# Tile table pieces moved between batches and engines, constant products on TensorE, and one wait moved to a transfer

### What is the reference?

```python
attn_out = _mha(x, ...)                                  # 16 heads of 8
x = _layernorm(x + attn_out, ln1_g, ln1_b)
gp = softmax(xt @ w_group + b_group); g_idx = argmax(gp)  # 4 groups
ep = softmax(einsum('td,gde->tge', xt, w_expert) + b_expert)
flat_e = g_idx * 2 + argmax(ep of g_idx)                  # 8 experts
h = relu(xt @ w1[e] + b1[e]); y = h @ w2[e] + b2[e]
x = _layernorm(x + y * (g_prob * e_prob), ln2_g, ln2_b)
return x_in + x
```

### Which lines change?

The first table's pieces run at other places: the compare at the end of turn 26, the count of full tiles and two small operations around turn 27, the sums in turn 28, and the ends and rows at the end of turn 29. The seven operations on the taken tiles move from VectorE (turn 29) to GpSimd, behind the loop. TensorE runs 5, 2, 3 and 3 products of constants in turns -1, 0, 1 and 2; nobody reads them. For the first scatter of each group and for each output, the order of waits is changed so that the last wait is one of the transfer itself and not of an instruction of its own (`passed`).

```diff
@@ -383,6 +383,7 @@
         HALF = TOK // 2
         LEAD = 2
         FLOW = range(-LEAD, B + 1)
+        GAPS = {-1: 5, 0: 2, 1: 3, 2: 3}
 
         def group(u, back):
 
@@ -695,9 +696,15 @@
                 if b + 1 < GB:
                     row_id(p, b + 1)
                 if b == 0:
-                    pool.wait_ge(S("route_chain"), p * ROUTE + SLOT_LINK)
-                    pool.wait_ge(S("row_x1"), p + 1).then_inc(S("passed"), 1)
-                pool.wait_ge(S("row_ids"), p * GB + b + 1)
+                    pool.wait_ge(S("row_ids"), p * GB + 1)
+                    if p == G - 1:
+                        pool.wait_ge(S("row_x1"), p + 1).then_inc(S("passed"), 1)
+                        pool.wait_ge(S("route_chain"), p * ROUTE + SLOT_LINK)
+                    else:
+                        pool.wait_ge(S("route_chain"), p * ROUTE + SLOT_LINK).then_inc(S("passed"), 1)
+                        pool.wait_ge(S("row_x1"), p + 1)
+                else:
+                    pool.wait_ge(S("row_ids"), p * GB + b + 1)
                 pool.indirect_dma_start(sorted_rows, bass.IndirectOffsetOnAxis(ap=slot_i[:, p % 2, b:b + 1], axis=0),
                                         rows[:, p % 2, b, :], None, bounds_check=DUMMY - 1, oob_is_err=False)\
                     .then_inc(S(f"scattered{p % 2}"), 16)
@@ -771,8 +778,28 @@
                 if u == B - 3:
                     scatter(norm - 1, 3)
 
+            def taken_ends():
+
+                pool.wait_ge(S("table_ready"), 2)
+                pool.memset(upto_first[:, 0:1], 0.0).then_inc(S("taken_chain"), 1)
+                pool.memset(taken[:, EXPERTS:EXPERTS + 1], 0.0).then_inc(S("taken_chain"), 1)
+                pool.tensor_scalar(upto_first[:, 1:EXPERTS + 1], cum[:, :], float(FIRST), None, ALU.min)\
+                    .then_inc(S("taken_chain"), 1)
+                pool.wait_ge(S("taken_chain"), 3)
+                pool.tensor_tensor(taken[:, 0:EXPERTS], upto_first[:, 1:EXPERTS + 1], upto_first[:, 0:EXPERTS],
+                                   ALU.subtract).then_inc(S("taken_chain"), 1)
+                pool.wait_ge(S("taken_chain"), 4)
+                pool.tensor_tensor(turn[:, :], taken[:, 1:EXPERTS + 1], taken[:, 0:EXPERTS], ALU.subtract)\
+                    .then_inc(S("taken_chain"), 1)
+                pool.wait_ge(S("taken_chain"), 5)
+                pool.tensor_scalar(turn[:, :], turn[:, :], float(N), float(REGION), ALU.mult, ALU.add)\
+                    .then_inc(S("taken_chain"), 1)
+                pool.tensor_scalar(t_base[:, :], C("tile")[:, 0:LATER], taken[:, 0:1], float(N), ALU.add, ALU.mult)\
+                    .then_inc(S("taken_chain"), 1)
+
             def rest(k):
                 if k == 1:
+                    taken_ends()
                     norm1_power(G - 1)
                 if k == 2:
                     pool.wait_ge(S("in_rows0"), 16 * G // 2)
@@ -789,8 +816,8 @@
                 rest(k)
                 t = k - LAST
                 if t >= 0:
-                    pool.wait_ge(S(f"in_tile{t % RING}"), turn_of(t, RING))
-                    pool.wait_ge(S("fin_ready"), t + 1).then_inc(S("passed"), 1)
+                    pool.wait_ge(S(f"in_tile{t % RING}"), turn_of(t, RING)).then_inc(S("passed"), 1)
+                    pool.wait_ge(S("fin_ready"), t + 1)
                     number = tile_s[:, t % RING, 2 * D + 1:2 * D + 2].bitcast(I32)
                     pool.indirect_dma_start(out, bass.IndirectOffsetOnAxis(ap=number, axis=0),
                                             fin[:, t % OUTS, :], None, bounds_check=TOK - 1, oob_is_err=False)\
@@ -1251,6 +1278,12 @@
                     pe.wait_ge(S("ex_ready"), 3 * u + 2)
                     gate_folds()
 
+            def fill(u):
+
+                room = HB if u < GB else Y0
+                for _ in range(GAPS.get(u, 0)):
+                    pe.matmul(room[:, 0:D], C("before"), C("ones"), start=True, stop=True)
+
             rounds(pe, step)
             pe.wait_ge(S("halves_ready"), 4)
             for u in FLOW:
@@ -1279,6 +1312,9 @@
                     pe.wait_ge(S("ex_ready"), 3 * u + 2)
                 if batch(u - 4):
                     residual(u - 4)
+                if u == -1:
+                    pe.wait_ge(msg_evac, STEPS + 1)
+                fill(u)
                 if batch(u + LEAD):
                     pe.wait_ge(S("tops_ready"), 2 * (u + LEAD) + 1)
                 if batch(u - 1):
@@ -1776,9 +1812,12 @@
             wide = lambda ap: ap.unsqueeze(2).broadcast_to([128, EXPERTS, 32])
             upto = C("upto").rearrange("p (a b) -> p a b", a=EXPERTS)
 
+            def tile_sums():
+
+                then(dve.tensor_tensor(ntu[:, :, :], upto, row8(nt[:, :], EXPERTS), ALU.mult))
+
             def tile_ends(n):
 
-                then(dve.tensor_tensor(ntu[:, :, :], upto, row8(nt[:, :], EXPERTS), ALU.mult))
                 then(dve.tensor_reduce(cum[:, :], ntu[:, :, :], AX_X, ALU.add))
                 then(dve.tensor_tensor(behind[:, 0:n, :], C("tile")[:, 0:n].unsqueeze(2).broadcast_to([128, n, EXPERTS]),
                                        row8(cum[:, :], n), ALU.is_ge))
@@ -1799,37 +1838,20 @@
                 dve.wait_ge(S("rank_mm"), COUNTED)
                 then(dve.tensor_scalar(spare[:, :], Y1[:, GT // 2:GT // 2 + EXPERTS], float(1 - N), None, ALU.add))
 
-            def first_full():
-
-                then(dve.tensor_tensor(full[:, :, :], C("start").unsqueeze(1).broadcast_to([128, EXPERTS, 32]),
-                                       wide(spare[:, :]), ALU.is_lt))
-                then(dve.tensor_reduce(nt[:, :], full[:, :, :], AX_X, ALU.add))
-                then(dve.tensor_scalar(hop[:, :], nt[:, :], float(-N), float(REGION), ALU.mult, ALU.add))
-                then(dve.tensor_scalar(t_base[:, 0:FIRST], C("tile")[:, 0:FIRST], float(N), None, ALU.mult))
-
-            def first_ends():
-
-                dve.wait_ge(S("st_mm"), 2 * (B - GB))
-                tile_ends(FIRST)
-
-            def first_rows():
-
-                tile_rows(0, FIRST)
-
-            def first_taken():
-
-                dve.wait_ge(S("table_ready"), 2)
-                then(dve.memset(upto_first[:, 0:1], 0.0))
-                then(dve.tensor_scalar(upto_first[:, 1:EXPERTS + 1], cum[:, :], float(FIRST), None, ALU.min))
-                then(dve.memset(taken[:, EXPERTS:EXPERTS + 1], 0.0))
-                then(dve.tensor_tensor(taken[:, 0:EXPERTS], upto_first[:, 1:EXPERTS + 1], upto_first[:, 0:EXPERTS],
-                                       ALU.subtract))
-                then(dve.tensor_tensor(turn[:, :], taken[:, 1:EXPERTS + 1], taken[:, 0:EXPERTS], ALU.subtract))
-                then(dve.tensor_scalar(turn[:, :], turn[:, :], float(N), float(REGION), ALU.mult, ALU.add))
-                then(dve.tensor_scalar(t_base[:, :], C("tile")[:, 0:LATER], taken[:, 0:1], float(N), ALU.add, ALU.mult))
+            def first_full(part):
+
+                if part == 0:
+                    then(dve.tensor_tensor(full[:, :, :], C("start").unsqueeze(1).broadcast_to([128, EXPERTS, 32]),
+                                           wide(spare[:, :]), ALU.is_lt))
+                elif part == 1:
+                    then(dve.tensor_reduce(nt[:, :], full[:, :, :], AX_X, ALU.add))
+                else:
+                    then(dve.tensor_scalar(hop[:, :], nt[:, :], float(-N), float(REGION), ALU.mult, ALU.add))
+                    then(dve.tensor_scalar(t_base[:, 0:FIRST], C("tile")[:, 0:FIRST], float(N), None, ALU.mult))
 
             def last_full():
 
+                dve.wait_ge(S("taken_chain"), 7)
                 then(dve.tensor_scalar(cnt[:, :], Y1[:, GT // 2:GT // 2 + EXPERTS], (N - 1) / 2, 1.0 / N, ALU.add, ALU.mult))
                 then(dve.tensor_scalar(spare[:, :], cnt[:, :], WHOLE, None, ALU.add))
                 then(dve.scalar_tensor_tensor(nt[:, :], spare[:, :], WHOLE, taken[:, 0:EXPERTS], ALU.subtract, ALU.subtract))
@@ -1861,6 +1883,11 @@
                         if norm == COUNTED - 1:
                             first_counts()
                         route(norm, range(12, 13))
+                    if u == B - GB - 1:
+                        first_full(1)
+                    if u == B - GB:
+                        dve.wait_ge(S("st_mm"), 2 * (B - GB))
+                        tile_sums()
                     if batch(u - 2):
                         normalise(u - 2)
                 if batch(u - 4):
@@ -1874,17 +1901,17 @@
                     route(norm, range(0, 6))
                 if b == 1 and normed:
                     route(norm, range(6, 12))
-                if u == B - 3:
-                    first_taken()
                 if b == 2 and normed:
                     route(norm, range(13, ROUTE))
                 if b == 3 and whole:
                     norm1_variance(done)
+                if u == B - GB - 2:
+                    first_full(0)
                 if u == B - GB - 1:
-                    first_full()
```

(7 more changed lines are left out.)

### What does the profiler show before the change?

One profiled execution on the slowest core, in us unless ns is written; L12 is line 12 of the kernel. 1 busy time (PEld: TensorE's weight loads), 2 busy tenths in 40 slices (PEclk: granted clock), 3 DMA queues, 4 the chain that ended last, 5 costly groups with the idle time before them and its releaser, 6 DMA issues. The chain is left out here.

```text
span 531.3 us, 14967 instructions
## 1 busy us (share of the span) xinstructions
PE 482.1 (91%) x4945; PEld 331.7 (62%) x4945; DVE 425.7 (80%) x1190; ACT 380.8 (72%) x1151; POOL 272.5 (51%) x462
## 2 busy tenths in 40 slices
PE   5998889999999999999978999999999878789990
PEld 3765556667776767766534565656565545689990
DVE  2489988888888888999864568888888887898992
ACT  3567688888887888777844767768687754678990
POOL 0485763332222223303623445678788756577774
PEclk9999999999999999999998999999999998989996
DMA  8800799999999200040420000001104113525530
GB/s 345 336 1 2 230 296 300 290 295 283 307 297 301 69 0 0 22 138 1 163 76 2 3 1 2 12 23 51 43 33 182 41 51 100 144 86 146 150 108 10
DMA packets 49955, 65.65 MB, mean 124 GB/s; under 512 B 2509, under 2 KB 45522, under 8 KB 48736
## 3 DMA queue, kind: packets, MB, share of 16 engines
q1 hardware_dynamic: 47104, 58.42, 37.7%
q0 software_dynamic: 2784, 6.37, 3.4%
HBM read 21.04 MB, written 44.19 MB: 123 GB/s over the span
## 5 line engine op out<-in xcount | busy, mean ns | idle before, releaser
L1605 DVE TENSOR_REDUCE nm<-SC 128x8 f32<-128x1024 f32 x64 | 75.4, 1219 | 30.1 <-PE SC L1099 29.4
L2120 ACT ACTIVATE room_p<-ST 128x512 f32<-128x512 f32 (+1 forms) x96 | 64.1, 739 | 37.5 <-PE ST L1118 37.5
L1501 DVE TENSOR_REDUCE room_w<-SC 128x512 f32<-128x2048 f32 x32 | 73.0, 2281 | 1.0 <-PE SC L928 1.0
L600 POOL TENSOR_TENSOR spread<-parts,units 128x48 bf16<-128x48 bf16 x32 | 8.8, 275 | 124.5 <-DVE parts L1476 124.5
L2027 ACT ACTIVATE room_w<-room_w,shift 128x128 f32<-128x128 f32 x128 | 49.7, 390 | 19.4 <-DVE shift L1510 19.4
L2018 ACT ACTIVATE room_w<-ST,cv 128x128 f32<-128x128 f32 x128 | 36.4, 365 | 18.4 <-PE ST L943 18.4
L795 POOL DMA_INDIRECT out<-room_v x39 | 38.2, 981 | 12.5 <-issue 8.2
L701 POOL DMA_INDIRECT sorted_rows<-room_w,slot_i x32 | 33.4, 1042 | 17.7 <-issue 9.3
L943 PEld LDWEIGHTS ST<-room_w 128*128 128x128 f32 x256 | 33.1, 191 | 14.2 <-issue 13.0
L1112 PE MATMUL ST<-room_v,room_w 32*128 32x512 f32 x256 | 37.3, 651 | 4.8 <-DVE room_w L1629 1.9
L2036 ACT ACTIVATE room_w<-room_w,inv 128x128 f32<-128x128 f32 x128 | 41.0, 407 | 0.1
(11 more groups left out here) (302 smaller groups left out, 1330.7 us busy)
## 6 DMA issues: line engine op xcount, KB each, us to landing
sorted_rows<-w SPq DMA_DIRECT2D x8, 4290.0 KB, 38.2
room_v<-sorted_rows SPq DMA_DIRECT2D x39, 130.0 KB
x_t<-xT SPq DMA_DIRECT2D x2, 1024.0 KB, 8.3
ctx_t<-adj SPq DMA_DIRECT2D x1, 2048.0 KB, 16.9
biased_rows<-room_w SPq DMA_DIRECT2D x2, 1024.0 KB, 4.3
room_w<-biased_rows SPq DMA_DIRECT2D x8, 256.0 KB
room_w<-mask SPq DMA_DIRECT2D x1, 1536.0 KB, 19.8
w<-weights SPq DMA_DIRECT2D x1, 1356.0 KB, 8.9
```

The costliest lines, as they stand in the source:

```text
L1501: dve.tensor_reduce(logit[:, :, :], SC[:, :, :].rearrange("p b (i m) -> p b m i", i=TYPES), AX_X, ALU.max)\
L1605: dve.tensor_reduce(nm[:, v % 2, 2 * PER_R * pair:2 * PER_R * (pair + 1)], SC[:, 2 * pair:2 * pair + 2, :].rearrange("p r (i n) -> p (r i) ...
L2120: act.activation(ex[:, v % 2, first:last, :], ST[:, first:last, :], ACT.Exp)\
```

### How fast was the old version?

| | |
|---|---|
| median of 3 runs | 533.03 us (532.96 to 533.29) |
| the profiled execution | 533.24 us, span 531.3 us |
| mean granted clock of TensorE | 0.981 |
| busy over the span | PE 91%, DVE 80%, ACT 72%, POOL 51% |
| one 128x128 f32 product (mean of line 943) | 0.276 us |
| DVE, end of turn 27: full tiles and ends (L1804 to L1785) | 428.08 to 430.5 us |
| DVE, end of turn 28: rows of the table (L1789 to L1794) | 435.62 to 436.6 us |
| DVE, turn 29: taken tiles (L1822 to L1829) | 441.35 to 444.4 us |
| POOL idle ahead of the last L677, at 459.04 us | 3.65 us |

### What did the forecast say?

TensorE paces attention from batch 1 to 28, then VectorE's table work, at the end GpSimd's row transfers; 1.4 + 2.0 + 1.0 + 1.0 = 5.4 us saved takes 533.0 to 527.6 us, between 525.0 and 530.8.

### What happened to the run time?

New time over old: 0.9959, so close to no change.

The changed kernel took 530.51 us, median of 7 runs (529.90 to 531.84), beside 533.17 us for the kernel before in as many (532.71 to 535.21). The ratio is 0.9959, with a 95% interval from 0.9939 to 0.9979: faster by 0.2 to 0.6%. By the medians that is 2.7 us, half of the 5.4 us forecast; by the ratio it is 2.2 us. The profiled execution (530.51 us) has a span of 528.6 us, where the one of before had 531.3 us.

What follows compares the result with a forecast made beforehand.

Steps and rivals of the forecast that it cites:

- third term: TensorE's 1.92 us wait at batch 30: 3.1 us of taken tiles leave VectorE, 2.0 us of table come; saves 1.0 us.
- The clock behind turn 30: Behind TensorE's wait at batch 30: of 1.7 us clock loss, 1.0 us counted as saved with the shorter wait.
- The constant products at batches -1 to 2: TensorE's clock at batch 1 holds, 1.7 us, less 0.3 us overrun at batches 1 and 2: saves 1.4 us.
- The table's pieces in turns 26 to 28: TensorE's 1.34 and 0.71 us waits for row maxima: spread pieces mostly fit VectorE's own waits; saves 2.0 us.
- The waits at the transfers: At scatters and outputs: moving the last wait to the transfer should save next to nothing, and not for each tile.
- That the end follows GpSimd's chain: From group 6's scatters to the last output GpSimd paces; the end moves by as much as those scatters move.
- The late table as a rival: Products overrun without holding the clock; table some 4 us later delays tile loads: 535 us; chance of slower 0.07.

### Why was the prediction right in direction and twice too large: its third term failed?

**The direction and the range were right.** 533.0 us was to become 527.6 us, between 525.0 and 530.8 us. It became 530.5 us, at the upper edge. The gain of 2.7 us (ratio 0.9959, 0.9939 to 0.9979) is half of what was forecast; only 0.3 us kept it inside the range.

**The main cause of the shortfall.** The forecast let the end of the first tile table come to turn 29 at 2.0 us, the sum of what its operations took at their old places, where GpSimd ran indirect transfers and small operations beside them, but no product. At the new place GpSimd runs the two 128x512 row products of group 5, 1.3 us each. Two table operations on 13 elements were held until these ended: 1.63 and 1.24 us where 0.17 us is usual, 2.5 us in all. TensorE's wait in turn 30 was to shrink by 1.0 us, from 1.92 us; it grew to 3.13 us. This is shown by a run, not only read: with GpSimd's row products held back until the table was done, the two took 0.17 us each, the wait was 0.60 us, and the ratio went from 0.9959 to 0.9912, 2.5 us less (2.3 us by the medians), where 2.7 us was missing.

**The step that failed.** It is the third term of the sum, on the wait of TensorE that VectorE's turns 29 and 30 cause (the product at 445.43 us before, in TensorE's own turn 31): saved 1.0 us, and 1.0 us of clock behind it. Measured: 1.2 us lost by the start of these products (3.81 us in hand one turn earlier, 2.62 us then), and no clock gained. The forecast counted 4.4 us there without the clock. Two slips lie in it.
- The taken tiles' 3.1 us on VectorE was read as work. One operation of it, on 26 elements, had 1.86 us; its neighbours on 8 had 0.17 us. Eighteen elements more don't cost 1.7 us. With GpSimd's products held back in the kernel before, it took 0.24 us, the wait of 1.92 us in turn 30 fell to 0.44 us, and the kernel took 532.3 us (0.9975, 0.9958 to 0.9993). What left turn 29 was thus some 1.4 us of work and a hold of 1.6 us; what came was 2.0 us of work and, from the same two products, 2.5 us of hold.
- The price of an operation was carried from one place to another without asking what the neighbour engine does there.

**The clock behind turn 30.** TensorE lost 1.7 us at a lower clock behind its wait before (0.82 and 0.75 over two stretches of 4 us) and the same after (0.81 and 0.76). I had counted on 1.0 us back from a shorter wait. The wait was longer. With it at 0.60 us, in the run with the row products held back, the granted clock was 1.00 throughout these 8 us. That fits the forecast's condition, but the length of the wait does not decide it alone: with the constant products alone in the kernel before, the wait was 1.93 us and the clock 1.00 over 444 to 452 us.

**The constant products at batches -1 to 2.** They were to save 1.7 us of clock less 0.3 us of overrun. The clock was 1.00 there, and TensorE's turn 28 began 1.6 us earlier. That term was sized about right (1.4 us). Its size isn't fixed, though: with all else changed but these products left out, the same stretch lost 3.3 us in the profiled execution (and 3.4 us more behind turn 30), and the whole took 533.3 us (0.9989, 0.9970 to 1.0009). Alone, in the kernel before, they gave 0.9987 (0.9969 to 1.0004), which is not clear of zero: the stretch gained 1.7 us in the profiled execution, but behind the old wait for the row maxima the clock fell.

**The table's pieces in turns 26 to 28.** They were to save 2.0 us and saved 2.2 us (1.63 us in hand at TensorE's turn 28, 3.81 us at its turn 30). They fitted in VectorE's own waits as forecast. But what was moved out of there came back one turn on: with the table in its old places and the rest of the change kept, the kernel took 530.3 us (0.9929, 0.9904 to 0.9955), not slower than with it spread. The part that went to GpSimd was priced right: the taken tiles took 1.75 us there (452.78 to 454.53 us), where 2 us or so was forecast.

**The waits at the transfers.** Forecast at nothing, and nothing was found: set back, the kernel took 530.97 us (0.9944, 0.9921 to 0.9966), and outputs stood 0.30 us apart in both.

**That the end follows GpSimd's chain.** Right for the change: 2.67 us earlier at the first scatter of group 6, 2.53 us at the first output, 2.41 us at the last. It doesn't hold for any gain. With the row products held back, the first of these came 3.3 us earlier still and the end only 1.7 us: 0.5 us was lost by the first output, while VectorE waited 1.74 us for the load of group 7's rows, issued behind thirteen tile loads, and 1.2 us among the outputs. With the row products held back in the kernel before, the first output came 2.3 us earlier and the last only 0.02 us, behind nine gaps of 1.45 us where GpSimd's own pace is 1.28 us; VectorE waited for TensorE's tiles there, 1.45 us apart. With the load of group 7's rows moved ahead of the last four tile loads, the kernel took 527.4 us, and 526.0 us when run again (0.9866 and 0.9863, about 0.983 to 0.990). That version is some 7 us below the kernel before, more than the change was forecast to give, and 3 to 4.5 us below the change by the medians.

**The late table as a rival.** The forecast's way to a slower kernel was a table that comes 4 us later and holds the loads. As changed, it did little: SyncE waited 0.7 us for the table, but the tile loads began at 442.92 us, 3.6 us earlier than before (446.52 us), where the table had long been done and they stood behind the load of group 6's rows. One turn later still, they began at 445.97 us, and it mattered: VectorE waited 4.13 us for group 7's rows, and the kernel took 531.8 us (0.9961), no better than the change although turn 30 was clean.

### What carries over to other kernels?

Before a small VectorE operation is moved, look at what GpSimd runs at its new place: a `tensor_tensor` or `tensor_scalar` whose tensors all lie in SBUF may be held to the end of a long GpSimd operation, and behind it all that waits. A VectorE operation of a few elements that takes 1 us or more where its like takes 0.17 us was a hold each time here, and should be priced as one; ordering the two engines by one wait was worth about as much (2.3 us by the medians) as the whole change (2.7 us). When such a gain is collected, follow it to the end, since the next limits (here a load queued behind others, and TensorE's 1.45 us a tile among the outputs) may take half of it or all.

### What did the runs show of the hardware?

- Beside a GpSimd product of 128x512 f32, a VectorE `tensor_tensor` with two SBUF sources and a `tensor_scalar` from SBUF took up to 1.12 us where 0.17 us is usual, and ended when the product did; reductions (0.37 us), `bn_stats` (0.30 us) and operations that read PSUM (0.17 us) were not touched. The Trainium skill, GPSIMD Engine Reference, 1. Specifications, says that GpSimd's way into SBUF is shared with VectorE, with contention for instructions in a 2-port mode or with two SBUF inputs. The trace agrees for the forms with two SBUF inputs, and the hold lasted until the GpSimd operation ended; in which mode the single-source forms ran no run here shows. A held operation can stand in the trace as begun ahead of the product, by 0.29 us in the kernel after and 0.53 us in the kernel before. Beside GpSimd's indirect transfer a `tensor_tensor` with two SBUF sources took its usual 0.17 us (at 439.22 us with the row products held back).
- The same wait of TensorE may or may not be followed by a fall of the granted clock. Behind the wait of 1.34 us in turn 28 the clock was 1.00 in the profile of before; behind one of 1.35 us at the same place it fell in two other kernels, so that the first product took 1.93 us where 1.08 us is usual, and behind one of 1.34 us in a third, whose program is that of before up to there (1.71 us). A term for the clock is best given as a range.
